# A selective-scan block on 8 cores: xi loaded two steps ahead, and another end

## Chip, cores and metric

The kernel runs on the 8 cores of one Trainium2 chip, each with two of the 16 images and no traffic between cores. The time is the device time of the slowest core, in microseconds (us). PE is TensorE, DVE is VectorE, ACT is ScalarE, POOL is GpSimd and SP is SyncE, which here only starts DMAs. A core has 16 DMA engines.

## What is computed

For each image x of 128 channels and 64x64 pixels, in fp32:

```python
h  = silu(depthwise3x3(conv1x1(x, fc1_w) + fc1_b, dw_w) + dw_b)      # 256 channels
xi, z = split(conv1x1(h, in_proj_w) + in_proj_b)                     # 256 and 256
xi = silu(xi)
# for both directions k over the 4096 tokens (k = 1 runs backwards), per channel c and state n of 16:
dt, B, C = split(x_proj_w[k] @ xi)                                   # ranks 16, 16, 16
dt = softplus(dt_proj_w[k] @ dt + dt_proj_b[k])
h[n] = h[n] * exp(dt * A[k, c, n]) + dt * xi * B[n]                  # along the tokens
y  += sum_n h[n] * C[n] + Ds[k] * xi
y  = layernorm(y) * norm_w + norm_b                                  # over channels
y  = conv1x1(y * silu(z), out_proj_w) + out_proj_b
out = conv1x1(layernorm2(y), fc2_w) + fc2_b + x
```

## The kernel before, in words

**Steps.** An image's 4096 tokens are cut into 8 stretches ("windows") of 512. A step is one window in one direction: 2 images x 2 directions x 8 windows are 32 steps, 0 to 31. A step has 16 slots, one for each state n, and each engine has its own program over these slots, written out by hand; semaphores join the engines, and each engine takes its instructions strictly in order.

**One state.** For state n, ACT makes decay = exp(dt * A) (`decays`, L1025), DVE makes u = dtx * B (L1327) into PSUM and runs the scan over 512 tokens, twice, for the two halves of the 256 channels (L1334), POOL multiplies h by C (hc, L1446), and PE turns hc to tokens-by-channels and adds it into `y_bank` (L600 from `add_y`, three slots later). decay, h and hc are rings of four, so a scan waits for hc of four states before. For a few states of a step (`exchanged`) POOL makes u instead (L1433) and ACT puts the decay into PSUM (L1045). The rows of B and C for two states at a time come by DMA to all partitions (`bc_rows`, 1 MB, started by ACT at even slots).

**Preparing the next step.** In step s, PE computes the 48 low ranks of window s + 1 from xi (`low_ranks`, L634, slot 1) into `pre_bank`; ACT copies them out (L977, slot 2) and sends B and C to DRAM; PE and ACT make dt (slots 3 to 5), POOL the sum and dt * xi (slots 8 to 11). `low_ranks` waits for s_xi_in, which counts the DMAs of xi and of the three weights of a direction (low_w, dt_w, dt_b), and for ACT to have emptied `pre_bank` of the half window projected before it (`silu_xi_z`, L939, slot 0).

**Where xi comes from.** Half windows of 256 tokens go through convolution and in_proj once ("pre" work, up to two in a step, until step 20), and xi and z go to DRAM. For the first 8 steps xi is taken from SBUF; for step s + 1 from 8 on, SP loads the window into one of two xi buffers (`load_window`, L507 to L519) as the first thing of its step s, and reloads the three weights with it, each time. SP's order in a step: load_window, load_z, load_x, the halo rows for the next convolution, the stores of finished half windows (L497, L499), and last `store_out`, which waits for a result that comes at slot 12.

**After a window's second direction** (steps 8 to 16 and 24 to 31) follow, one and two steps behind ("post1", stretch p1, and "post2", stretch p2): y out of PSUM (`total_y`, slot 2), sums for the layer norm, inverse root on POOL (L1400, L1403), `normalize` on ACT (L1118), turn to channels on PE (`turn1`), `affine1` on ACT (L1070), `gate` with z on POOL (L1411), `out_proj` on PE (L697, L698), copy, second norm, `turn2`, `copy_ot` (L1090), `fc2` (L715 adds x, L720), `finish_out` (L1065) and the store (L541). The 16 stretches of a core are 0 to 15. After step 31, stretch 14 still has the second gate and all from out_proj on ahead of it, and stretch 15 everything; the code behind `walk(step)` does both, a whole stretch at a time on each engine.

## Time and profile before

| | us |
|---|---|
| median of 3 runs (1861.37, 1863.85, 1871.79) | 1863.85 |
| the profiled execution | 1861.65 |
| its span, on core 2, the slowest | 1859.9 |
| spans of the other cores | 1849.0 to 1854.8 |

The profile is of core 2 where no other is named. Its page gives busy times by engine, a chain of waits and the costliest groups of instructions; the trace answers by stage, by line and in order of time. "Idle before" is the time in which an engine stood still ahead of an instruction, with what ended it behind the arrow; "issue" means that nothing in the profile shows it. x2, x4 behind a row count instructions, and an fp32 matmul counts as two, a transpose as one. PEclk is the share of 2.4 GHz that was granted to PE.

### The profile page before, as it was taken

What the parts mean: (1) busy time and instruction counts of PE and PEld (TensorE: products, weight loads), DVE (VectorE), ACT (ScalarE), POOL (GpSimd) and SP (SyncE); (2) the same over time, 40 slices, a digit from 0 to 9 for tenths busy, and PEclk for the clock granted to TensorE, in tenths of its full rate; (3) what the DMA queues carried; (4) which work ended last, traced back from release to release, by engine and by line L of the source; (5) the groups of instructions that cost most, each with busy time, mean ns of one, the idle gap of its engine ahead of it and who ended that gap; (6) DMA issues with size and microseconds to landing.
All of it is one profiled execution on the core that took longest, in us unless ns stands there. A gap on an engine that the chain in (4) does not pass through costs nothing. (4 is left out here: it accounts for less than half of the span.)

```text
span 1859.9 us, 22886 instructions; the slowest of 8 cores (1849.0 to 1859.9 us)
## 1 busy us (share of the span) xinstructions
PE 1421.1 (76%) x7012; PEld 1077.6 (58%) x7012; DVE 1724.8 (93%) x1968; ACT 1350.7 (73%) x2500; POOL 1640.9 (88%) x830
## 2 busy tenths in 40 slices
PE   5899998887778877787877777866666776776665
PEld 4687776675566655565655655644444554554553
DVE  1779999999999989999999999999999999999991
ACT  2777788887677788887878767675555678777763
POOL 0388999999999999998999999999999999999982
PEclk9988889998788899998989888776656687887786
DMA  3654555566564565655656455554455445564431
GB/s 85 204 155 186 180 187 185 167 193 208 192 202 169 170 207 162 208 184 174 211 188 199 165 186 205 187 184 172 164 177 199 157 169 195 189 202 175 169 129 34
DMA packets 111646, 328.90 MB, mean 177 GB/s; under 512 B 44982, under 2 KB 62608, under 8 KB 78756
## 3 DMA queue, kind: packets, MB, share of 16 engines
q10 hardware_dynamic: 38912, 270.55, 42.2%
q1 hardware_dynamic: 72612, 56.90, 10.7%
q8 instruction: 55, 0.90, 0.2%
q14 instruction: 67, 0.55, 0.1%
HBM read 304.35 MB, written 23.07 MB: 176 GB/s over the span
## 5 line engine op out<-in xcount | busy, mean ns | idle before, releaser
L1446 POOL TENSOR_TENSOR hc<-h,bc_rows 128x1024 f32<-128x1024 f32 x512 | 1203.7, 2365 | 163.1 <-DVE h L1334 138.4
L1334 DVE TENSOR_TENSOR_SCAN h<-decay,carry,u_bank 128x512 f32<-128x512 f32 x726 | 886.4, 1263 | 3.6 <-ACT carry L1039 3.6
L600 PE MATMUL y_bank<-ident,hc 128*128 128x128 f32 x4096 | 663.5, 318 | 245.0 <-POOL hc L1446 216.3
L600 PEld LDWEIGHTS y_bank<-ident,hc 128*128 128x128 f32 x4096 | 560.4, 165 | 414.7 <-POOL hc L1446 314.6
L1025 ACT ACTIVATE decay<-dt,A 128x512 f32<-128x512 f32 x836 | 554.0, 715 | 114.7 <-DVE h L1334 88.1
L1327 DVE TENSOR_TENSOR u_bank<-dtx_bank,bc_rows 128x512 f32<-128x512 f32 x836 | 531.4, 681 | 1.7 <-ACT dtx_bank L999 1.7
L1334 DVE TENSOR_TENSOR_SCAN h<-u_bank,carry,decay 128x512 f32<-128x512 f32 x170 | 207.6, 1263 | 22.2 <-issue 15.2
L1433 POOL TENSOR_TENSOR decay<-dtx,bc_rows 128x1024 f32<-128x1024 f32 x94 | 222.6, 2368 | 2.3 <-DMA bc_rows<-bc_scratch 2.3
L1045 ACT ACTIVATE u_bank<-dt,A 128x512 f32<-128x512 f32 x188 | 128.0, 688 | 90.6 <-DVE h L1334 89.9
L610 PE MATMUL post_bank<-x_halo,conv_w 128*128 128x256 f32 x504 | 136.4, 422 | 14.4 <-ACT xi L939 11.4
L1334 DVE TENSOR_TENSOR_SCAN h<-decay,u_bank 128x512 f32<-128x512 f32 x110 | 127.7, 1202 | 11.6 <-ACT carry L1039 11.1
L610 PE MATMUL pre_bank<-x_halo,conv_w 128*128 128x256 f32 x504 | 128.3, 397 | 2.4 <-DMA x_halo<-in_x 2.4
L634 PE MATMUL pre_bank<-xi,low_w 128*48 128x512 f32 x128 | 84.1, 794 | 56.3 <-DMA dt_b<-in_dt_b 31.0
L610 PEld LDWEIGHTS post_bank<-x_halo,conv_w 128*128 128x128 f32 x504 | 102.9, 214 | 30.2 <-issue 15.7
L610 PEld LDWEIGHTS pre_bank<-x_halo,conv_w 128*128 128x128 f32 x504 | 96.1, 202 | 15.5 <-DMA x_halo<-in_x 3.5
L644 PE MATMUL pre_bank<-low_rows,dt_w 16*128 16x512 f32 x126 | 86.7, 773 | 4.0 <-ACT dt_lin L1008 4.0
L1007 ACT ACTIVATE dt_exp<-pre_bank,dt_b 128x512 f32<-128x512 f32 x63 | 43.4, 689 | 57.8 <-PE pre_bank L644 57.6
L1428 POOL TENSOR_TENSOR dtx<-dt,xi 128x512 f32<-128x512 f32 x62 | 79.4, 1281 | 0.0
L1418 POOL TENSOR_TENSOR dt<-dt_exp,dt_lin 128x512 f32<-128x512 f32 x62 | 79.3, 1278 | 0.0
L600 PE MATMUL post_bank<-ident,o 128*128 128x128 f32 x116 | 27.2, 380 | 59.5 <-ACT o L1118 57.8
L634 PEld LDWEIGHTS pre_bank<-xi,low_w 128*48 128x48 f32 x128 | 16.5, 153 | 95.0 <-issue 57.2
L697 PE MATMUL post_bank<-out_w,gated 128*128 128x256 f32 x232 | 65.1, 409 | 4.5 <-ACT o L1082 4.3
(163 smaller groups left out, 1529.5 us busy)
## 6 DMA issues: line engine op xcount, KB each, us to landing
bc_rows<-bc_scratch ACTq DMA_DIRECT2D x256, 1024.0 KB, 5.2
xi<-xi_scratch SPq DMA_DIRECT2D x24, 512.0 KB, 6.1
z_in<-z_scratch SPq DMA_DIRECT2D x16, 512.0 KB, 6.1
z_scratch<-z_out SPq DMA_DIRECT2D x29, 256.0 KB, 6.0
xi_scratch<-xi SPq DMA_DIRECT2D x16, 256.0 KB, 3.0
xi_scratch<-xi_out SPq DMA_DIRECT2D x16, 256.0 KB, 5.9
x_in<-in_x SPq DMA_DIRECT2D x16, 256.0 KB, 6.7
out<-result SPq DMA_DIRECT2D x16, 256.0 KB, 2.1
```

The source lines that it names most:

```text
L600: return mm(out, in_, ident[:, :], is_transpose=True, start=start, stop=True, skip_group_check=True)
L610: last = mm(out, conv_w[:, tap, a * P:(a + 1) * P], x_halo[par][:, dy:dy + ROWS, dx:dx + W], start=(tap == 0), stop=False)
L634: last = mm(pre_bank[0:LOW, :], low_w[:, c, :], xi[par][:, c, :], start=(c == 0), stop=(c == HALVES - 1))
L644: mm(pre_bank[:, :], dt_w[:, a * P:(a + 1) * P], low_rows[0:RANK, :], start=True, stop=True).then_inc(s_dtp, 1)
L1025: last = run(decay[:, n % RING, a, :], dt[s % 2][:, a, :], ACT.Exp, scale=A[:, s // WINS % DIRS, a, n:n + 1])
L1045: run(u_bank[a][:, :], dt[s % 2][:, a, :], ACT.Exp, scale=A[:, s // WINS % DIRS, a, n:n + 1]).then_inc(s_sdecay, 1)
L1327: V.tensor_tensor(u_bank[a][:, :], dtx_bank[a][:, :], bc_rows[:, n % C_RING, 0, :], ALU.mult).then_inc(done, 1)
L1334: V.tensor_tensor_scan(h[:, n % RING, a, way], rows[0], rows[1], 0.0 if st.fresh else carry[:, n, a:a + 1], ALU.mult, ALU.add).then_inc(do ...
L1418: G.tensor_tensor(dt[par][:, a, :], dt_exp[:, a, :], dt_lin[:, a, :], ALU.add).then_inc(s_dt, 1)
L1428: G.tensor_tensor(dtx[:, a, :], dt[par][:, a, :], xi[par][:, a, :], ALU.mult).then_inc(s_dtx, 1)
L1433: G.tensor_tensor(decay[:, n % RING, :, :], dtx[:, :, :], bc_rows[:, n % C_RING, 0, :].rearrange("p (a n) -> p a n", a=1).broadcast_to((P, ...
L1446: G.tensor_tensor(hc[:, n % RING, :, :], h[:, n % RING, :, :], bc_rows[:, n % C_RING, 1, :].rearrange("p (a n) -> p a n", a=1).broadcast_t ...
```

## The change

- `load_window` is called for step s + 2, in SP's step s behind the stores of finished half windows and ahead of `store_out`. It waits for `low_ranks` of step s + 1 and for the `skip` of step s. The weights are loaded once for a direction (every 8 steps) instead of in every step, and `xi_in_count` counts accordingly.
- In step 31 stretch 14 is taken further: its squares at slot 6, inverse root at slot 7, normalize at 9, turn and affine at 10 and 11, gate at 10 and 11, out_proj at 12 and 13, copies with sums at 13 and 14, squares for the second norm at 15. Its second norm is summed by ACT and no longer by DVE. SP loads x and z of stretch 15 within the step.
- Stretch 15 goes another way: z is multiplied ahead by the norm's weight and bias on ACT (`gate_w`, `gate_b`); PE projects the bias part first (`base_end`); y stays in PSUM and is treated in two pairs of blocks, its statistics read from PSUM by DVE, the root by Ln and Exp on ACT, one pair normalized by ACT and the other by DVE; the turned pair is multiplied by `gate_w` on DVE and projected on top of the base; the second norm, fc2 and the store go by pairs too.

```diff
--- before.py
+++ after.py
 def xi_in_count(s):
-    return 48 if s < DIRECT else 48 + 64 * (s - DIRECT + 1)
+    return 48 * (s // WINS + 1) + 16 * max(s - DIRECT + 1, 0)
...
-SUMMED_BY_SCALAR = (range(IMAGES * WINS - 1), range(8, 14))
+SUMMED_BY_SCALAR = (range(IMAGES * WINS - 1), range(8, 15))
...
+        gate_w, gate_b = dt_lin, dt_exp
+        x_end = hidden[:, :, :].rearrange("p a n -> p (a n)")
+        o_end = yt
+        o_t_end = dt[0]
+        result_end = xi_out[:, :, :].rearrange("p a n -> p (a n)")
+        y_pairs = [y_bank[:, 2 * i:2 * i + 2, :] for i in range(2)]
...
-            def load_window(s1, b, k, win, par, skips=0):
+            def load_window(s1, b, k, win, skips):
 
                 src = xi_dram[b, :, :, win * WIN:(win + 1) * WIN]
-                stored = 16 * (b * PRES + 2 * win + 2)
-
-
                 wait(sp, s_skip, skips)
-                wait(sp, s_xi_st, stored)
-                wait(sp, s_dtx, 2 * (s1 - 1))
-                wait(sp, s_low, s1 - 1)
-                wait(sp, s_lin, 2 * s1)
-                sp.dma_start(xi[par][:, :, :], src).then_inc(s_xi_in, 16)
-                load_directions_weights(k)
+                wait(sp, s_xi_st, 16 * (b * PRES + 2 * win + 2))
+                wait(sp, s_dtx, HALVES * (s1 - 1))
+                wait(sp, s_low, s1)
+                if s1 % WINS == 0:
+                    wait(sp, s_lin, HALVES * s1)
+                    load_directions_weights(k)
+                sp.dma_start(xi[s1 % 2][:, :, :], src).then_inc(s_xi_in, 16)
...
                 b, k, w, s = st.b, st.k, st.w, st.s
-                skips = b * WINS + k * w
-                if not st.last and s + 1 >= DIRECT:
-                    k1, w1 = divmod((s + 1) % STEPS, WINS)
-                    load_window(s + 1, (s + 1) // STEPS, k1, w1 if k1 == 0 else WINS - 1 - w1, (s + 1) % 2, skips)
                 if st.post1:
...
+                s2 = s + 2
+                if DIRECT <= s2 < IMAGES * STEPS:
+                    b2, k2, w2 = s2 // STEPS, s2 // WINS % DIRS, s2 % WINS
+                    load_window(s2, b2, k2, w2 if k2 == 0 else WINS - 1 - w2, b * WINS + k * (w + 1))
+                if st.last:
+                    sp.dma_start(x_end, x_flat[IMAGES - 1, :, 0:WIN]).then_inc(s_x_end, 16)
+                    load_z(st.p1 + 1, IMAGES - 1, 0)
                 if st.post2:
                     store_out(st.p2, st.p2 // WINS, WINS - 1 - st.p2 % WINS)
+                if st.last:
+                    load_x(st.p1, IMAGES - 1, 1)
...
-            load_z(end - 1, IMAGES - 1, 0)
-            for p in (end - 2, end - 1):
-                load_x(p, IMAGES - 1, end - 1 - p)
-            for p in (end - 2, end - 1):
-                store_out(p, IMAGES - 1, end - 1 - p)
+            store_out(end - 2, IMAGES - 1, 1)
+            sp.wait_ge(s_res_end, 1)
+            sp.dma_start(out_flat[IMAGES - 1, :, 0:HALF], result_end[:, 0:HALF]).then_inc(s_out_st, 16)
+            sp.wait_ge(s_res_end, 2)
+            sp.dma_start(out_flat[IMAGES - 1, :, HALF:WIN], result_end[:, HALF:WIN]).then_inc(s_out_st, 16)
...
@@ PE, in the steps @@
-                    if st.post1:
+                    if st.last:
+                        if n in (10, 11):
+                            turn1(st.p1, n - 10, pre_bank)
+                        if n == 12:
+                            pe.wait_ge(s_g, 2 * st.p1 + 2)
+                            for j in (0, 1):
+                                out_proj(st.p1, j, pre_bank)
+                        if n == 13:
+                            pe.wait_ge(s_res, st.p2 + 1)
+                            for j in (2, 3):
+                                out_proj(st.p1, j)
+                    elif st.post1:
...
@@ PE, after the steps @@
+            def base_end(i):
+                if i == 0:
+                    pe.wait_ge(s_gate_w, 4)
+                    pe.wait_ge(s_u0, plain_before(s_end * STATES))
+                for j in (2 * i, 2 * i + 1):
+                    out = dtx_bank[i][:, j % 2 * INNER:(j % 2 + 1) * INNER]
+                    for c in range(HALVES):
+                        mm(out, gate_b[:, c, j * P:(j + 1) * P], out_w[:, c, :], start=(j % 2 == 0 and c == 0), stop=False,
+                           skip_group_check=True)
+                    mm(out, ones[:, :], split_w[:, INNER:2 * INNER], start=False, stop=True, skip_group_check=True)
...
+            for i in range(2):
+                base_end(i)
             for a in range(HALVES):
...
+                turn2(end - 2, a, (pre_bank, post_bank)[a])
+            for i in range(2):
+                turn_end(0, i, yt, u_bank[i])
+            for i in range(2):
+                out_proj_end(i)
+            pe.wait_ge(s_ot, 2 * (end - 2) + 2)
+            add_x(end - 2, pre_bank)
+            fc2(end - 2, pre_bank)
+            pe.wait_ge(s_x_end, 16)
+            for i in range(2):
+                mm(u_bank[i][:, 0:HALF], ident[:, :], x_end[:, i * HALF:(i + 1) * HALF], start=True, stop=False)
+            for i in range(2):
+                turn_end(1, i, o_end, (z_banks[0], z_banks[1])[i])
+            for i in range(2):
+                fc2_end(i)
...
@@ ACT, in the steps @@
+                    if st.last:
+                        if n == 6:
+                            sum_squares(0, yt, st.p1)
+                        if n == 9:
+                            normalize(0, yt, st.p1)
+                        if n in (13, 14):
+                            copy_o(st.p1, n - 13, (pre_bank, post_bank)[n - 13])
+                        if n == 15:
+                            sum_squares(1, o, st.p1)
...
+                    if st.last and n in (10, 11):
+                        affine1(st.p1, n - 10, pre_bank)
...
@@ ACT, after the steps @@
+            act.wait_ge(s_z_in, 16 * end)
+            for a in range(HALVES):
+                run(gate_b[:, a, :], z_in[:, a, :], ACT.Copy, scale=norm1_b[:, a:a + 1]).then_inc(s_gate_w, 1)
+            for a in range(HALVES):
+                run(gate_w[:, a, :], z_in[:, a, :], ACT.Copy, scale=norm1_w[:, a:a + 1]).then_inc(s_gate_w, 1)
+            normalize(1, o, end - 2)
...
+            for i in range(2):
+                pair_root(0, i)
+            normalize_end(0, 0, y_pairs[0], yt)
+            for a in range(HALVES):
+                copy_ot(end - 2, a, (pre_bank, post_bank)[a])
+            pair_root(1, 0)
+            normalize_end(1, 0, dtx_bank[0].rearrange("p (j n) -> p j n", j=2), o_end)
+            pair_root(1, 1)
+            finish_out(end - 2, pre_bank)
+            act.wait_ge(s_turn_end[1], 1)
+            nc.scalar.copy(o_t_end[:, :, 0:HALF], z_banks[0].rearrange("p (a n) -> p a n", a=HALVES)).then_inc(s_ot_end[0], 1)
+            for i in range(2):
+                act.wait_ge(s_fc_end, i + 1)
+                run(result_end[:, i * HALF:(i + 1) * HALF], u_bank[i][:, 0:HALF], ACT.Identity,
+                    bias=fc2_b[:, 0:1]).then_inc(s_res_end, 1)
...
@@ DVE, after the steps @@
+            dve.wait_ge(s_y, IMAGES * STEPS * STATES)
...
+            for i in range(2):
+                pair_norm(0, i, y_pairs[i])
+            for i in range(2):
+                pair_shift(0, i)
+            normalize_last(0, y_pairs[1], yt)
+            for i in range(2):
+                tok = slice(i * HALF, (i + 1) * HALF)
+                dve.wait_ge(s_turn_end[0], i + 1)
...
+                V.tensor_tensor(gated[:, :, tok], u_bank[i].rearrange("p (a n) -> p a n", a=HALVES), gate_w[:, :, tok],
+                                ALU.mult).then_inc(s_gated_end, 1)
...
+            for i in range(2):
+                dve.wait_ge(s_op_end, i + 1)
+                pair_norm(1, i, dtx_bank[i].rearrange("p (j n) -> p j n", j=2))
+                pair_shift(1, i)
+            normalize_last(1, dtx_bank[1].rearrange("p (j n) -> p j n", j=2), o_end)
...
@@ POOL, in the steps @@
-                    if st.post1 and n == 10:
+                    if st.post1 and n == (7 if st.last else 10):
                         inverse_root(0, st.p1)
...
-                    if st.post1 and n == 14:
+                    if st.last and n in (10, 11):
+                        gate(st.p1, n - 10)
+                    elif st.post1 and not st.last and n == 14:
                         gate(st.p1, 0)
...
@@ POOL, after the steps @@
-            gate(end - 2, 1)
-            inverse_root(0, end - 1)
             inverse_root(1, end - 2)
-            gate(end - 1, 0)
-            gate(end - 1, 1)
-            inverse_root(1, end - 1)
```

The helpers named there are short: `turn_end` turns the four 128x128 pieces of a pair after `normalize_end` or `normalize_last`; `out_proj_end` has four matmuls for each pair; `fc2_end` two of 256 columns; `pair_norm` two statistics and two aggregates on DVE; `pair_root` one Ln and one Exp of 128x2 on ACT; `pair_shift` one instruction of 128x2 on DVE; `normalize_end` two activations of 128x256 from PSUM; `normalize_last` the same on DVE.

## Rows read from the trace of the kernel before

**Rows 1.** Page, part 1: busy time, share of the span and instructions of each engine.
```profile
PE 1421.1 (76%) x7012; PEld 1077.6 (58%) x7012; DVE 1724.8 (93%) x1968; ACT 1350.7 (73%) x2500; POOL 1640.9 (88%) x830
```

**Rows 2.** Stages of core 2: stretch, length, busy of each engine, clock, DMA share.
```profile
core 2: us, PE busy (x) PEld busy (x) DVE busy (x) ACT busy (x) POOL busy (x), PEclk, DMA share, GB/s
59.60:234.90 175.30, 162.82 (x778) 129.08 (x777) 161.37 (x180) 139.40 (x219) 139.80 (x66) 0.83 0.54 180
665.00:1069.00 404.00, 317.65 (x1687) 237.56 (x1688) 380.34 (x459) 326.43 (x631) 378.72 (x202) 0.92 0.57 188
1069.00:1382.00 313.00, 220.40 (x988) 165.25 (x987) 311.80 (x337) 197.94 (x328) 307.30 (x145) 0.70 0.52 182
1761.00:1814.00 53.00, 34.44 (x192) 27.94 (x193) 53.00 (x58) 32.19 (x77) 47.92 (x26) 0.79 0.36 130
1814.00:1860.00 46.00, 25.91 (x88) 16.53 (x86) 5.29 (x25) 15.70 (x31) 9.77 (x11) 0.69 0.10 34
```

**Rows 3.** The same view, steps 11 to 17 of core 3, steps 0 to 2 of core 0.
```profile
665.40:1057.80 392.40, 321.05 (x1696) 241.11 (x1696) 380.20 (x459) 326.34 (x631) 380.02 (x204) 0.92 0.60 193
...
59.30:228.30 169.00, 145.14 (x779) 115.26 (x778) 161.01 (x181) 139.75 (x219) 139.75 (x66) 0.96 0.59 186
```

**Rows 4.** Timeline around step 14: start us, us, engine, line, what, idle before.
```profile
829.40 0.57 SPq L518 DMA_DIRECT2D xi<-xi_scratch  x1
...
842.18 3.62 PE L634 MATMUL pre_bank<-xi,low_w 128*48 128x512 f32 x4 [6.28 <-DMA dt_b<-in_dt_b]
...
854.36 2.46 DVE L1334 TENSOR_TENSOR_SCAN h<-u_bank,carry,decay 128x512 f32<-128x512 f32 x2 [3.94 <-issue]
```

**Rows 5.** Who waited for low_ranks, steps 11 to 17: core 2, core 3 (us, times).
```profile
  ACT low_rows L977: 11.7, 5
...
  ACT low_rows L977: 1.0, 2
```

**Rows 6.** Timeline, a load issued early, and low_ranks that uses it.
```profile
1136.61 0.57 SPq L518 DMA_DIRECT2D xi<-xi_scratch  x1
...
1174.45 1.92 PE L634 MATMUL pre_bank<-xi,low_w 128*48 128x512 f32 x4 [1.20 <-ACT xi_out L939]
```

**Rows 7.** Timeline of step 31.
```profile
1794.65 2.06 ACT L1118 ACTIVATE o<-o,shift,rstd 128x256 f32<-128x256 f32 x4
...
1804.53 2.44 DVE L1334 TENSOR_TENSOR_SCAN h<-decay,carry,u_bank 128x512 f32<-128x512 f32 x2
...
1807.13 0.78 ACT L1070 ACTIVATE gated<-post_bank,norm_b,norm_w 128x512 f32<-128x512 f32 x1 [0.75 <-PE post_bank L600]
...
1811.61 2.44 DVE L1334 TENSOR_TENSOR_SCAN h<-decay,carry,u_bank 128x512 f32<-128x512 f32 x2
...
1814.13 2.35 POOL L1446 TENSOR_TENSOR hc<-h,bc_rows 128x1024 f32<-128x1024 f32 x1
```

**Rows 8.** Timeline of the end, after the last scan.
```profile
1816.53 1.97 PE L600 MATMUL y_bank<-ident,hc 128*128 128x128 f32 x8 [1.71 <-POOL hc L1446]
...
1818.29 1.89 PE L697 MATMUL post_bank<-out_w,gated 128*128 128x256 f32 x4
...
1820.13 1.03 PE L697 MATMUL post_bank<-out_w,gated 128*128 128x256 f32 x4
...
1844.06 1.88 PE L720 MATMUL post_bank<-o_t,fc_w 128*128 128x512 f32 x4
...
1852.83 3.78 PE L720 MATMUL u_bank<-o_t,fc_w 128*128 128x512 f32 x4 [0.68 <-ACT o_t L1090]
...
1856.65 0.69 ACT L1065 ACTIVATE result<-u_bank,fc_b 128x512 f32<-128x512 f32 x1 [3.87 <-PE u_bank L720]
1857.36 0.34 SPq L541 DMA_DIRECT2D out<-result  x1
```

**Rows 9.** Groups by shape, DVE and ACT, the end: busy us, mean ns of one.
```profile
L1311 DVE BATCH_NORM_STATS2 stats<-yt 128x6 f32<-128x256 f32 x4 | 1.4, 413 | 8.8 <-ACT yt L1058 8.8
L1318 DVE BATCH_NORM_AGGREGATE moments<-stats 128x2 f32<-128x6 f32 x12 | 1.1, 157 | 0.1
...
L1110 ACT ACTIVATE var_eps<-moments,eps 128x4 f32<-128x4 f32 x3 | 0.9, 289 | 0.8 <-DVE moments L1318 0.8
```

**Rows 10.** Page, part 6: DMA issues, KB each, median us to landing.
```profile
xi<-xi_scratch SPq DMA_DIRECT2D x24, 512.0 KB, 6.1
```

127 lines of the change are left out of this document (78 added, 49 removed).

## The prediction, made before the change was run

> **What bounds the kernel now.** The page's busy shares come first: VectorE (DVE) is busy for 93% of the span, GpSimd (POOL) for 88% [rows 1]. So the question is where DVE idles, and the table of stages answers it. Over steps 11 to 17 of the profiled core, core 2, DVE idles 404.00 - 380.34 = 23.7 us; over steps 18 to 23 only 313.00 - 311.80 = 1.2 us; in step 31, the last, nothing; and after the last scan come 46 us in which it works 5.3 us [rows 2]. The change is in two of these stages, the 23.7 and the 46.
>
> Why steps 11 to 17 idle is read in the timeline of step 14. SP issues the load of the next xi at 829.40, and three weight loads behind it. PE's low_ranks (L634) is held for 6.28 us and starts at 842.18, when the last of them, dt_b, has landed. ACT works in the order of its program and stands at the copy of that result (L977); its decays come late, and DVE waits 3.94 us at 854.36 [rows 4]. Over the seven steps ACT stood at that copy for 11.7 us on core 2 and 1.0 us on core 3 [rows 5], and core 3's DVE idled 392.40 - 380.20 = 12.2 us [rows 3]. Where core 2's load was issued early, at 1136.61, low_ranks ran 38 us later and was held for 1.20 us, by ACT's emptying of the same PSUM bank and by no DMA [rows 6].
>
> **xi two steps ahead.** Of the 24 loads from DRAM 12 were early already (windows 8 to 11 and 20 to 27). The other 12 (windows 12 to 19 and 28 to 31) move by most of a step: from behind store_out of the step before their own to a place ahead of store_out, two steps before their own. There SP now waits for skip of the running step (slot 4 of 16) and for its low_ranks (slot 1). Queued behind on SP is store_out, whose result comes at slot 12, then the next step's loads: none becomes late. The load lands more than half a step ahead of its use. The 21 repeated loads of each of the three weights go; SP is no bound, and I cost that at nothing.
>
> The gain: low_ranks still waits for ACT's emptying of the bank, so the idle time falls to what core 3 has, not to zero: 23.7 - 12.2 = 11.5 us on core 2. Ends: 0, if something else is as late for ACT, and 13.5, if the late loads that core 3 too had (1.0 us at the copy) and their sequels go. What the change does not touch is the start: core 2 takes 175.3 us for its first three steps at a clock of 0.83, core 0 takes 169.0 at 0.96 [rows 2, 3]. A run in which no core starts like core 2 would be 6 us faster.
>
> **Stretch 14 inside the last step.** Its turns, gating, projection and sums (8 transposes, 16 matmuls of out_proj, 4 of the bias, two gates, four copies with sums, four squares) come into step 31, where DVE has no idle time to give. I follow it in the clock of before. ACT's normalize of stretch 13 starts at 1794.65 and takes 2.06 [rows 7]; that of stretch 14 now follows at once, as POOL has taken its inverse root at slot 7: 1798.8. Four transposes 1.0 (half of the eight at half clock, 1.97 [rows 8]), affine 0.78 [rows 7], decays of state 13 and a copy (three passes like the affine at most, 2.0), the second affine 0.78: 1803.4. POOL's first gate waits for that, with hc of states 11 to 15 queued behind it. An hc takes 2.35 [rows 7], a gate, half as many elements, 1.2: two gates and five hc, 14.2, end at 1817.6, against 1814.13 + 2.35 = 1816.5 before. DVE's scan 15 starts at 1811.61 and needs hc 11, done at 1806.9; its scan 13 starts at 1804.53 [rows 7] and needs those decays, done at 1801.9. So 2.6 us are to spare at the decays and 4.7 at POOL; beyond these each us late costs DVE one. Price of the step: 1.1 us, at its end.
>
> **The end.** The last scan ends at 1811.61 + 2.44 = 1814.05 [rows 7], the span at 1859.9: 45.8 us. Now:
> - y complete: hc 15 at 1817.6, its eight transposes 1.97 [rows 8]: 1819.6.
> - Base projections of the last stretch, put ahead of all else on PE: 16 matmuls of 256 columns, four for 1.89 at half clock and 1.03 at the full one [rows 8]; one four at half and three at full, 5.0: 1824.6. Eight transposes of stretch 14, 1.97: 1826.5. Beside it DVE's statistics (0.41 and 0.16 for a block [rows 9]), ACT's normalize of stretch 14 (2.06), roots and the new normalization, done about 1824, hide behind PE. Without that cover the base would cost nothing, and the turns would come at 1824.
> - Turn of the first pair 0.9, gated product 0.8, out_proj on top of the base 1.3: 1829.5. Statistics of that pair 1.1, Ln and Exp, shift: 1831.5. DVE goes on with the second pair: 1834.4.
> - PE meanwhile adds the second pair (1830.6), x and fc2 of stretch 14 (2.8, fc2 alone 1.88 [rows 8]) and x of the last stretch (0.9): 1834.3. So PE and DVE arrive together. Turns of two pairs 1.4, a copy 0.7, fc2 of the second pair behind the first's 1.0, result of half a stretch 0.5 (0.69 for a whole one [rows 8]): 1838.0.
> - From the issue of the last store to the end 1859.9 - 1857.36 = 2.5 [rows 8]: 1840.5, which is 26.4 us after the last scan.
>
> Gain: 45.8 - 26.4 = 19.4. Not in the trace of before: Ln and Exp of 128x2 (nearest 0.29, 128x4 [rows 9]; between 0.1 and 0.6, I take 0.3), DVE's normalization of 128x256 from PSUM (nearest 0.41, the statistics of that size; between 0.3 and 0.7, I take 0.4), statistics from PSUM (between 0.3 and 0.8, taken as 0.41). Each stands in line twice at most: -1 to +3 us. The large bound is the clock. The granted clock of this stretch was 0.69 [rows 2], and the same four matmuls of fc2 took 1.88 us in one place and 3.78 in the other [rows 8]. All at half: base, turns, out_proj, x and fc2 are 10 us later together, and the gain is 9.4. All at full, with PE no longer last: 23.
>
> **Sum.** 1861.65 (the profiled execution: span 1859.9 and 1.8 around it) - 11.5 - 19.4 = 1830.7. The median of the runs shown is 2.2 us above that execution and the highest 10; I add nothing for it, as loads that come late by chance are what goes.
>
> **Rivals.**
> (a) Half clock at the end, or the gate in step 31 so late that hc 15 slips: 1861.65 - 11.5 - 9.4 = 1840.8. For: the 0.69. Against: from 1798 on PE has more to do than before.
> (b) The stall of steps 11 to 17 only changes its name, ACT's emptying or PE's queue ending it: 1861.65 - 19.4 = 1842.2. For: core 3 still idles 12 us. Against: rows 4 and 6 side by side.
> (c) Slower: the 12 moved loads now travel beside z, x and the halo rows and delay bc_rows, and DVE stalls on the rows of B. An xi load takes 6.1 us to land [rows 10]. To undo the 30.9 and lose another 9.3 DVE must wait 40.2 / 12 = 3.4 us for each moved load: 1871. Against: six steps with the early load idle 1.2 us together [rows 2].
> (d) The load isn't earlier, SP being held at its new waits, and the end gains little by its new order: 1858 to 1864.
>
> On (c) the Trainium skill has a rule (page DMA: Bandwidth & Descriptors, section Issuing engines are not separate DMA queues): transfers started by different engines run on the same 16 DMA engines and interleave. By that rule xi does take from bc_rows at its new place, and (c) would be a matter of degree; steps 18 to 23, with a DMA share of 0.52 and the early load among them, show that degree as nothing that DVE feels.
>
> **Numbers.** Forecast 1830.7 with 0.72, its own range 1822 to 1837; (a) 0.11; (b) 0.09; (c) 0.04; (d) 0.04. About 0.5%, 9 us, is what a measurement of this kernel can tell from no change. Faster by more: forecast, (a), (b) and a little of (d), 0.93; within it 0.03; slower 0.04. The range runs from 1819 (a start like core 0's, 6 less, and the better end, 4 less, with 2 of margin) to 1841, which takes in (a).
>
> **What would show it.** Right: low_ranks of steps 11 to 17 released by ACT and never by a DMA; DVE idle there for 10 to 13 us on every core; no idle time of DVE in step 31; hc 15 ending 3 to 6 us after the last scan; 24 to 29 us from the last scan to the end, with PE's base among what ends last. Wrong: DVE waiting in steps 9 to 19 for bc_rows, or for ACT as long as before; DVE stopped in step 31 behind hc 11 or the decays of state 13; an end of more than 33 us.

## The result and the profile after

The changed kernel took 1837.5 us (median of four runs, 1836.2 to 1842.9) against 1867.8 for the kernel before (four runs, 1861.4 to 1872.9): a ratio of 0.985, 95% interval 0.982 to 0.989. The forecast was 1830.7 with a range of 1819 to 1841, so the time lies in that range and 6.8 us above the forecast. It is 0.5 us above the forecast's own range, which ended at 1837, and nearer to rival (a) (1840.8) and rival (b) (1842.2) than to the forecast: the time alone does not decide between them, the stages do. The profiled execution took 1836.69 us; core 2 is again the slowest, with a span of 1834.7.

Busy time by engine, from the page of the changed kernel, answers [rows 1]:

```profile
PE 1442.0 (79%) x7034; PEld 1098.3 (60%) x7034; DVE 1728.3 (94%) x1971; ACT 1350.8 (74%) x2513; POOL 1634.9 (89%) x824
```

The table of stages of core 2, steps 0 to 2, 11 to 17, 18 to 23, step 31 and the end, answers [rows 2]:

```profile
core 2: us, PE busy (x) PEld busy (x) DVE busy (x) ACT busy (x) POOL busy (x), PEclk, DMA share, GB/s
59.40:237.00 177.60, 168.66 (x782) 134.22 (x782) 161.60 (x180) 139.48 (x219) 139.65 (x66) 0.80 0.63 176
669.10:1065.20 396.10, 322.13 (x1696) 240.16 (x1696) 380.20 (x459) 327.43 (x632) 379.41 (x203) 0.92 0.61 190
1065.20:1379.00 313.80, 216.40 (x978) 162.61 (x978) 311.90 (x338) 197.93 (x327) 307.30 (x145) 0.70 0.54 181
1757.80:1811.00 53.20, 37.58 (x206) 30.86 (x206) 53.17 (x59) 36.36 (x95) 48.20 (x27) 0.78 0.42 154
1811.00:1834.70 23.70, 17.88 (x94) 13.81 (x94) 8.46 (x27) 11.67 (x27) 4.63 (x4) 1.00 0.06 22
```

Every row of this kind gives the stretch (from and to, in us), its length, the busy time of PE, of PE's weight loads (PEld), of DVE, ACT and POOL, and then the granted clock, the share in which the DMA engines were busy, and GB/s.

DVE's idle time in steps 11 to 17 is 396.10 - 380.20 = 15.9 us (23.7 before, 12.2 forecast), step 31 still has none, and the end is 23.7 us long (45.8 before, 26.4 forecast) at a granted clock of 1.00 instead of 0.69. The first three steps took 2.3 us longer than before, at 0.80.

Who held low_ranks (L658) in steps 11 to 17, core 2, which answers [rows 5]:

```profile
its engine sat idle before it (us, times) until:
  ACT xi_out L1011: 27.5, 14
  issue: 4.8, 14
who waited for it (us, times):
```

No DMA holds it any more and nobody waits for it: the stall that the change went for is gone. But another has grown: the wait for the halo rows of the input. The same seven steps, first of the kernel before and then of the changed one (us and times that they were waited for, PE and PEld together, and how long the loads took):

```profile
  DMA x_halo<-in_x: 5.9, 5
...
DMA to landing us min/median/max: 3.9/7.7/11.1
```

```profile
  DMA x_halo<-in_x: 22.5, 11
...
DMA to landing us min/median/max: 3.3/9.6/13.0
```

The timeline of step 14 shows where it leads, beside [rows 4]. It is the step with the longest landing of the halo rows (13.0 us), and the only one of the seven in which the weights are loaded, for the direction that starts with step 16:

```profile
838.13 1.92 PE L658 MATMUL pre_bank<-xi,low_w 128*48 128x512 f32 x4 [1.51 <-ACT xi_out L1011]
...
849.28 0.57 SPq L547 DMA_DIRECT2D z_in<-z_scratch  x1
849.89 0.60 SPq L554 DMA_DIRECT2D x_in<-in_x  x1
850.53 1.03 SPq L510 DMA_DIRECT2D x_halo<-in_x  x2
...
854.56 2.35 SPq L524 DMA_DIRECT2D low_w<-in_low_w  x1
...
858.06 1.47 SPq L526 DMA_DIRECT2D dt_b<-in_dt_b  x1
...
859.57 0.60 SPq L538 DMA_DIRECT2D xi<-xi_scratch  x1
...
864.09 3.78 PE L634 MATMUL pre_bank<-x_halo,conv_w 128*128 128x256 f32 x8 [3.04 <-DMA x_halo<-in_x]
...
877.41 0.59 ACT L1162 COPY o_t<-post_bank 128x512 f32<-128x512 f32 x1 [2.37 <-PE post_bank L624]
...
888.51 0.19 ACT L1111 COPY carry<-h 128x4 f32<-128x4 f32 x1
888.83 2.45 DVE L1436 TENSOR_TENSOR_SCAN h<-decay,carry,u_bank 128x512 f32<-128x512 f32 x2 [2.21 <-ACT carry L1111]
```

SP issues z, x, the halo rows, two stores, the three weights and then the moved xi in one burst of 11 us. The convolution waits 3.04 us for its rows, and then runs at a granted clock of 0.62 (864 to 872 us), eight matmuls in 3.78 us where eight later ones take 1.89. PE's next transposes, which stand behind it, come late, and ACT waits 2.37 us for their result. From there ACT is busy almost without a gap up to its copy of the carry at 888.51, and DVE waits 2.21 us for that copy, late in the step, where before it waited early. The place of this wait is not new: 0.4 to 0.7 us were lost there in single steps of the kernel before too.

The end, after the last scan (which ends at 1810.97), beside [rows 8]:

```profile
1814.52 1.09 PE L624 MATMUL y_bank<-ident,hc 128*128 128x128 f32 x8 [1.21 <-POOL hc L1591]
...
1815.45 1.03 PE L941 MATMUL dtx_bank<-out_w,dt_exp 128*128 128x256 f32 x4
...
1819.02 1.00 DVE L1505 TENSOR_SCALAR yt<-y_bank,rstd,shift 128x256 f32<-128x256 f32 x2
...
1820.24 1.04 PE L624 MATMUL u_bank<-ident,yt 128*128 128x128 f32 x8
...
1821.62 3.72 PE L960 MATMUL dtx_bank<-out_w,gated 128*128 128x256 f32 x16 [0.35 <-DVE gated L1525]
...
1829.89 1.99 PE L969 MATMUL u_bank<-dt,fc_w 128*128 128x256 f32 x8 [0.24 <-ACT dt L1360]
...
1832.42 0.33 SPq L612 DMA_DIRECT2D out<-xi_out  x1
```

Every four matmuls of 256 columns take 1.03 us or less, the figure of the full clock in [rows 8]. DVE's normalization ends at 1820.02, PE's work ahead of the turns at 1820.4.

### The profile page after: what moved, and what is told of

Read it like the earlier page. It is cut to its first block, busy times and chain, and to the rows that moved or that the text cites. A ratio compares the mean times of both kernels' runs of the same rounds, so it can differ in the third digit from the quotient of the medians.

```text
span 1834.7 us, 22875 instructions; the slowest of 8 cores (1822.7 to 1834.7 us)
## 1 busy us (share of the span) xinstructions
PE 1442.0 (79%) x7034; PEld 1098.3 (60%) x7034; DVE 1728.3 (94%) x1971; ACT 1350.8 (74%) x2513; POOL 1634.9 (89%) x824
## 3 DMA queue, kind: packets, MB, share of 16 engines
q1 hardware_dynamic: 63348, 55.50, 10.8%
## 4 chain that ended last, share of the span: by engine, by line
POOL 26%; issue 23%; DVE 20%; PE 16%; ACT 11%; DMA 2%; ACTq 1%; DVEq 0%; SPq 0%; POOLq 0%
POOL hc L1591 17%; DVE h L1436 14%; DVE u_bank L1429 5%; PE post_bank L634 5%; PE y_bank L624 5%; POOL decay L1578 4%; ACT decay L1097 3%; POOL dt L1563 2%; POOL dtx L1573 2%; ACT gated L1172 1%; PE pre_bank L668 1%; ACT u_bank L1117 1%; PE pre_bank L658 1%; PE u_bank L634 1%; DMA decay<-in_edge_rows 1%
## 5 line engine op out<-in xcount | busy, mean ns | idle before, releaser
L624 PE MATMUL y_bank<-ident,hc 128*128 128x128 f32 x4096 | 675.3, 321 | 248.5 <-POOL hc L1591 215.3
L624 PEld LDWEIGHTS y_bank<-ident,hc 128*128 128x128 f32 x4096 | 570.6, 166 | 421.5 <-POOL hc L1591 305.8
L1578 POOL TENSOR_TENSOR decay<-dtx,bc_rows 128x1024 f32<-128x1024 f32 x94 | 222.1, 2362 | 12.8 <-DMA bc_rows<-bc_scratch 12.5
L1436 DVE TENSOR_TENSOR_SCAN h<-u_bank,carry,decay 128x512 f32<-128x512 f32 x170 | 207.9, 1267 | 18.0 <-issue 13.3
L634 PE MATMUL post_bank<-x_halo,conv_w 128*128 128x256 f32 x504 | 141.8, 436 | 6.7 <-ACT xi L1011 5.6
L1436 DVE TENSOR_TENSOR_SCAN h<-decay,u_bank 128x512 f32<-128x512 f32 x110 | 127.9, 1207 | 13.7 <-ACT carry L1111 12.3
L634 PE MATMUL pre_bank<-x_halo,conv_w 128*128 128x256 f32 x504 | 129.3, 399 | 10.2 <-DMA x_halo<-in_x 10.2
L634 PEld LDWEIGHTS post_bank<-x_halo,conv_w 128*128 128x128 f32 x504 | 106.5, 221 | 23.7 <-issue 8.2
L634 PEld LDWEIGHTS pre_bank<-x_halo,conv_w 128*128 128x128 f32 x504 | 96.1, 202 | 24.5 <-DMA x_halo<-in_x 12.3
L658 PE MATMUL pre_bank<-xi,low_w 128*48 128x512 f32 x128 | 75.0, 717 | 32.4 <-ACT xi_out L1011 26.4
L668 PE MATMUL pre_bank<-low_rows,dt_w 16*128 16x512 f32 x126 | 93.1, 826 | 2.5 <-ACT dt_lin L1080 2.3
L647 PE MATMUL pre_bank<-hidden,in_w 128*128 128x256 f32 x224 | 66.5, 451 | 0.0
L1071 ACT COPY dtx_bank<-dtx 128x512 f32<-128x512 f32 x64 | 36.8, 589 | 39.6 <-DVE u_bank L1429 36.8
```

The source lines that it names most:

```text
L624: return mm(out, in_, ident[:, :], is_transpose=True, start=start, stop=True, skip_group_check=True)
L634: last = mm(out, conv_w[:, tap, a * P:(a + 1) * P], x_halo[par][:, dy:dy + ROWS, dx:dx + W], start=(tap == 0), stop=False)
L658: last = mm(pre_bank[0:LOW, :], low_w[:, c, :], xi[par][:, c, :], start=(c == 0), stop=(c == HALVES - 1))
L668: mm(pre_bank[:, :], dt_w[:, a * P:(a + 1) * P], low_rows[0:RANK, :], start=True, stop=True).then_inc(s_dtp, 1)
L1436: V.tensor_tensor_scan(h[:, n % RING, a, way], rows[0], rows[1], 0.0 if st.fresh else carry[:, n, a:a + 1], ALU.mult, ALU.add).then_inc(do ...
L1578: G.tensor_tensor(decay[:, n % RING, :, :], dtx[:, :, :], bc_rows[:, n % C_RING, 0, :].rearrange("p (a n) -> p a n", a=1).broadcast_to((P, ...
```

## The experiments

Times are medians; ratios are to the kernel before, timed beside each of them, with 95% intervals. Its median moved between 1862.8 and 1867.8 us from one such group to the next. Idle is DVE's idle time in steps 11 to 17, end the time from the last scan to the end of the span, both as mean and (range) over the eight cores of the one profiled execution.

| kernel | time, us | ratio | idle, us | end, us |
|---|---|---|---|---|
| before | 1867.8 | 1 | 21.0 (12.2 to 24.6) | 46.1 (44.3 to 48.5) |
| changed | 1837.5 | 0.985 (0.982 to 0.989) | 14.7 (12.4 to 20.0) | 25.4 (23.7 to 28.0) |
| changed, again | 1836.6 | 0.985 (0.982 to 0.988) | 14.4 (11.8 to 17.9) | 24.4 (23.8 to 24.7) |
| new end only | 1841.7 | 0.987 (0.981 to 0.992) | 15.8 (11.9 to 21.4) | 25.3 (23.8 to 26.4) |
| xi ahead only | 1855.5 | 0.996 (0.994 to 0.999) | 12.9 (10.4 to 16.4) | 45.7 (44.9 to 46.2) |
| xi at slot 9 | 1830.0 | 0.981 (0.975 to 0.988) | 13.9 (11.7 to 16.5) | 24.5 (23.6 to 26.5) |
| weights each step | 1834.7 | 0.984 (0.978 to 0.990) | 13.6 (11.9 to 16.9) | 24.8 (24.2 to 26.0) |
| halo rows first | 1837.9 | 0.985 (0.983 to 0.987) | 12.8 (10.5 to 16.6) | 25.7 (24.4 to 27.8) |
| halo first, slot 9 | 1837.5 | 0.984 (0.983 to 0.986) | 13.3 (11.8 to 16.1) | 25.1 (23.7 to 26.6) |
| last stretch whole | 1858.4 | 0.995 (0.993 to 0.997) | 13.9 | 41.5 (39.7 to 43.5) |
| base left out | 1835.9, one run | | 13.4 | 25.5 (24.7 to 26.2) |
| last hc on DVE | 1833.3 | 0.983 (0.981 to 0.985) | 13.7 | 24.4 (22.8 to 28.1) |
| whole, y first | 1849.4, one run | | 14.1 | 40.4 (39.0 to 41.9) |
| whole, PE filled | 1847.6, one run | | 14.5 | 37.6 (36.5 to 38.4) |

**Each half of the change alone.** In the first run the new end stands with xi loaded as in the kernel before, at the start of SP's step; in the second xi is two steps ahead and the end is that of the kernel before. The first one's edit:

```diff
+                if not st.last and s + 1 >= DIRECT:
+                    k1, w1 = divmod((s + 1) % STEPS, WINS)
+                    load_window(s + 1, (s + 1) // STEPS, k1, w1 if k1 == 0 else WINS - 1 - w1, (s + 1) % 2, skips)
...
-                    load_window(s2, b2, k2, w2 if k2 == 0 else WINS - 1 - w2, b * WINS + k * (w + 1))
```

> The new end and stretch 14 in step 31, but xi and the three weights loaded as before, one step ahead. If the two parts of the change add up: the end after the last scan is as short as in the changed kernel (23.7 us on core 2 there, 45.8 before), DVE idles 19 to 24 us in steps 11 to 17 on most cores with PE's low_ranks released by dt_b, PE waits little for the halo rows (0 to 3 us), and the time is about 22 us under the kernel before, 4 to 8 above the changed one. Rival: the earlier xi gives the slowest core nothing, since its stall only moved to other loads; then this kernel takes the changed one's time within 3 us.

> xi two steps ahead, the old end. If the parts add up: 45 to 46 us after the last scan, 5 to 9 us under the kernel before; DVE idles 12 to 20 us in steps 11 to 17, low_ranks is never released by a DMA. If the moved load delays the other transfers of its place, PE waits for the halo rows there for 5 to 12 us on about half of the cores, as in the changed kernel; if those waits belong to the new end or to chance, 0 to 3 us as before.

The end by itself is worth 21.1 us (1862.8 to 1841.7), xi by itself 7.2 (1862.8 to 1855.5), together 28.3, against the 30.3 and 31.0 that the whole change gave in its two groups of runs. So the halves add up within the 5 us by which the median of the kernel before differs between those groups. Without xi ahead PE waits for dt_b up to 22 us on a core in steps 11 to 17; with it, on no core.

Two expectations were met in part. With the new end alone three cores idle 19 us or more, where most were expected to, and two have no wait for dt_b at all: the late weights are a matter of the single execution. So the idle time falls by 8.1 us with the old end (21.0 to 12.9) and by 1.1 beside the new end (15.8 to 14.7), with one profiled execution for each figure. With xi ahead alone PE waits for the halo rows 5.3 to 7.2 us on three cores, and with the new end alone 3.0 at most: it is the moved load that delays them, and not the new end.

**Where the moved load stands.** On top of the changed kernel, xi is issued only once dt of the next step is ready:

```diff
                 wait(sp, s_low, s1)
+                wait(sp, s_dt, HALVES * s1)
```

> The changed kernel with one more wait: xi for step s + 2 is loaded only after dt of step s + 1 is summed (slot 9 of step s, about 12 us later), behind the burst of z, x, halo rows and stores. It still lands some 20 us ahead of its use. If the load delays the halo rows and bc_rows because it travels with them: PE's wait for the halo rows in steps 11 to 17 falls from 10 us on core 2 (and 5 to 12 on cores 0, 4, 7) to 3 at most, DVE's idle time there to 10 to 12.5 us on every core, and the time is 2 to 5 us under the changed kernel. If place doesn't matter: idle time of 12 to 20 us and the changed kernel's time within 2 us.

Half of that came. PE's waits for x_halo fell from 12.3 us on the worst core to 5.6, POOL's for bc_rows from 12.8 to 4.0; but four cores still idled 15 to 16.5 us. The median is the lowest of all; halo rows first with the same wait was at 1837.5 in another group of runs, so I don't count those 7 us as this edit's.

**The weights in each step.**

```diff
-                if s1 % WINS == 0:
-                    wait(sp, s_lin, HALVES * s1)
-                    load_directions_weights(k)
+                wait(sp, s_lin, HALVES * s1)
+                load_directions_weights(k)
```

> The changed kernel, but with the three weights loaded again in every step, ahead of xi at its new place. The prediction cost their removal at nothing: the changed kernel's time within 2 us, idle time of DVE in steps 11 to 17 12 to 20 us. Rival: their many small pieces hold up the queue: PE waits longer for the halo rows (over 12 us on half of the cores), DVE idles 3 us more or above, and the time is 3 to 8 us longer.

An idle time of 13.6 us beside 14.7 and 14.4, and 1834.7 us: the 21 loads of each weight that the change takes away were worth nothing measurable. The rival's longer waits for the halo rows did come on some cores (13.8 us at most, 5.9 in the mean against 4.6 and 4.7), but DVE did not idle longer for it.

**The halo rows first.** In SP's step, one load moved:

```diff
+                if st.late is not None:
+                    pre_in(st.late)
                 if st.post1:
                     load_z(st.p1, st.p1 // WINS, st.p1_window)
...
-                if st.late is not None:
-                    pre_in(st.late)
```

> The changed kernel once more, as the standard for the runs beside it. Both theories: its median within 1830 to 1843 us, DVE idle in steps 11 to 17 of 12 to 20 us by core, and on the cores above 13.5 us PE's convolution waiting 5 us or more for x_halo. After the last scan 23.5 to 28 us.

> The changed kernel with one thing moved: the halo rows of a step's later unit are issued first in the step on SP, ahead of the loads of z and x. Theory: what is left of the idle time of steps 11 to 17 above its floor (11.5 us) is the moved xi load, which shares the DMA engines with the burst of loads in which the halo rows stood last; issued at the start of the step they land some 10 us before the convolution wants them. So PE's wait for x_halo in steps 11 to 17 falls from up to 12 us to under 2 us on every core, the late carries on ACT go with it, and DVE's idle time there is 11.5 to 12.5 us on every core (mean now 14.5): 2 to 3 us of the median, up to 8 on the worst core. Rival: the halo wait hides behind something else that is late there too (bc_rows on POOL, ACT's queue), and the idle time stays at 12 to 20 us although the wait for x_halo is gone. Second rival: the halo rows put in front delay z, and the gate and the blocks behind it come later: idle above 16 us on most cores.

> The halo rows first, and xi two steps ahead issued from slot 9 on (behind dt of the next step) instead of in the burst. Theory: with the halo rows early the place of the xi load no longer matters, so this is within 1.5 us of the halo rows alone in DVE's idle time of steps 11 to 17 (11.5 to 12.5 us on every core), and the waits of POOL for bc_rows, up to 13 us a core with the load in the burst, fall below 4 us. Rival: the waits for bc_rows cost by themselves, and then this kernel is 2 us or more below the one with the halo rows alone.

The halo rows now land in 4.4 to 4.9 us (median of cores 0 and 1) and nobody waits for them, on any core. The mean idle time is 12.8 us against 14.7 and 14.4, and three cores have 10.5 to 10.8. But it is not 12 on every core, and the clock is mixed into the fall. Cores 0 to 3 of this run stood at a third clock level, 0.81 of the full one, through most of these steps (granted clock 0.78 to 0.79 from 660 to 1050 us on cores 0, 2 and 3, where core 2 of the changed kernel has 0.92 in these steps). Cores 0 and 2 of "xi ahead only", whose halo rows stand at the old place, were at that level too and idled 10.4 and 10.5 us. So what the halo rows' place gives is not shown; other runs that leave these steps as in the changed kernel spread from 13.4 to 14.7 us. On core 1 of this run, with 16.6 us, the wait has moved to bc_rows (who waited for the rows of B and C in steps 11 to 17, and how long the loads took):

```profile
  POOL decay L1578: 9.5, 4
...
DMA to landing us min/median/max: 4.7/6.5/15.5
```

On core 0, with 10.6 us, no row of that view names a DMA, and the slowest landing was 10.6 us. With xi at slot 9 as well no core waits over 3.2 us for bc_rows, yet one idles 16.1: its waits end at ACT's copy of the carry, with no DMA named behind it. TensorE's clock is behind it. This is step 12 of that core (core 5), at a granted clock of 0.69 from 760 to 771 us, and then step 12 of core 1 of the same run, at 1.00 from 753.9 to 765 us:

```profile
762.06 1.08 PE L625 MATMUL post_bank<-ident,o 128*128 128x128 f32 x4 [3.12 <-ACT o L1191]
...
764.64 1.91 PE L635 MATMUL pre_bank<-x_halo,conv_w 128*128 128x256 f32 x4
...
767.66 0.59 ACT L1163 COPY o_t<-post_bank 128x512 f32<-128x512 f32 x1 [2.57 <-PE post_bank L625]
...
776.80 2.45 DVE L1437 TENSOR_TENSOR_SCAN h<-decay,carry,u_bank 128x512 f32<-128x512 f32 x2 [1.69 <-ACT carry L1112]
```

```profile
755.00 0.63 PE L625 MATMUL post_bank<-ident,o 128*128 128x128 f32 x4 [3.27 <-ACT o L1191]
...
756.34 1.03 PE L635 MATMUL pre_bank<-x_halo,conv_w 128*128 128x256 f32 x4
...
757.95 0.59 ACT L1163 COPY o_t<-post_bank 128x512 f32<-128x512 f32 x1
```

At the half clock PE's transposes and the piece of the convolution before them take about twice as long, ACT waits 2.57 us for them, and its copy of the carry is 1.69 us late; on core 1 the same copies wait for nothing. In steps 11 to 14 of the fourteen traces here every core with a granted clock of 0.69 to 0.71 from 35 to 46 us into the step has a late carry of 1.5 to 1.75 us (22 of 22). At 1.00 there is none in 199 cases of 214. PE had waited as long before on both cores (3.12 and 3.27 us), so what let the clock fall on one and not on the other is open.

**What the two parts of the end earn.** The last stretch is finished whole, in the old way, with the last but one still inside the last step. What the text calls the new way of the last stretch is several things at once: two pairs of blocks, y left in PSUM, the roots on ACT, the gate on DVE, the base ahead. On PE, behind the last add_y:

```diff
-            for i in range(2):
-                base_end(i)
...
+            for a in range(HALVES):
+                turn1(end - 1, a, dtx_bank[a])
+            for j in range(BLOCKS):
+                out_proj(end - 1, j, u_bank[j // 2])
...
+            fc2(end - 1, u_bank[0])
```

> The changed kernel with the last stretch finished whole as before (y copied out of PSUM, statistics by four blocks, POOL's root, gate on POOL, projection without a base, one store), but with the last but one stretch still gated and projected inside the last step. Worked out from the end of the kernel before: y complete 4.65 us after the last scan (hc of the last state 3.5, eight transposes 1.15), copied 1 us, then 9.7 us to the end of the second affine, 2.6 of gates, 3 of projection and copy, and about 14.5 from there to the end: 35.5 us (33 to 38) against 45.8 before and 23.7 to 26 after. So theory: of the 22 us which the new end gives, some 10 are the last but one stretch out of the way and some 12 the pairs of blocks; the time is 8 to 13 us above the changed kernel's. Rival: the last but one stretch ran beside the last one's chain already and took only POOL's root and ACT's normalization from it, 3.3 us; then 41 to 43 us and 16 to 19 us above.

> As the run with the last stretch whole, but ACT copies y out of PSUM ahead of normalizing the stretch before, and PE adds x and projects the stretch before behind the last stretch's projection, as in the kernel before. That run's 41.5 us from the last scan to the end (39.7 to 43.5) hold 2.3 us in which y stood complete and ACT normalized the other stretch, and PE at the half clock. Theory: 38 to 40 us, so the last but one stretch out of the way earns 6 to 8 us of the 22 and the pairs the rest. Rival: the order doesn't matter since ACT's work only moves, 41 to 42 us.

> As the run beside it with y first, and six matmuls of 128x512 more on PE, into banks that are written anew afterwards, in the stretches where PE would wait: two each ahead of the first transposes, of the projection and of the second transposes. They change no result. Theory: a part of what the pairs earn is the clock: with PE busy through the end the granted clock stays above 0.9, the projection's matmuls and the last fc2 take half the time that they took in the run with the last stretch whole (0.26 and 0.47 us each instead of 0.48 and 0.94), and the end is 3 to 5 us shorter than beside it. Rival: the clock isn't a matter of PE's work in these stretches; the matmuls then stay at the half clock, take 2 us each, and the end is as long as beside it or longer.

The first expectation missed: 41.5 us is the rival's number, and the time is 21.8 us above the changed kernel's beside it (1836.6), more than even the rival's 16 to 19. With y copied first, as the old end did, it is 40.4, between theory and rival. So the last but one stretch out of the way earns 46.1 - 40.4 = 5.7 us, and the new way of the last stretch 40.4 - 24.4 (or 25.4) = 15 to 16; no run has the two pairs without the rest of it. The third run says how much of that is TensorE's clock. Stretches of core 5 in the run with y first, where PE waits between its pieces of work:

```profile
1816.20:1821.20 5.00, 2.34 (x10) 1.45 (x9) 0.00 (x0) 2.86 (x5) 0.04 (x1) 0.50 0.00 0
1821.20:1826.20 5.00, 2.79 (x8) 1.88 (x7) 0.00 (x0) 1.74 (x3) 2.48 (x2) 0.50 0.00 0
1826.20:1831.20 5.00, 5.00 (x17) 3.53 (x16) 0.00 (x0) 0.97 (x2) 0.00 (x0) 0.66 0.00 0
```

and of core 5 in the run with PE filled, from the same distance behind the last scan on:

```profile
1813.70:1818.70 5.00, 4.32 (x10) 1.90 (x8) 0.00 (x0) 2.73 (x5) 0.01 (x1) 0.62 0.00 0
1818.70:1823.70 5.00, 4.31 (x17) 2.62 (x18) 0.00 (x0) 1.88 (x4) 2.49 (x2) 1.00 0.00 0
1823.70:1828.70 5.00, 5.00 (x19) 2.99 (x18) 1.79 (x8) 1.32 (x3) 0.00 (x0) 1.00 0.00 0
```

Work that computes nothing shortened the end by 2.8 us (3 to 5 expected; the clock was expected above 0.9 and is 0.62 at first): four matmuls of the projection took 1.03 us instead of 1.91. The last fc2, behind a wait that was not filled, still took 3.54 us for its four, the half clock. So the clock can account for these 2.8 us of the 15, and by an estimate for some 1.7 more in that fc2 (3.54 against 1.88 at the full clock in [rows 8]); that the rest is the shorter chain no run shows by itself.

**PE's base left out.**

```diff
             def base_end(i):
...
-                    for c in range(HALVES):
-                        mm(out, gate_b[:, c, j * P:(j + 1) * P], out_w[:, c, :], start=(j % 2 == 0 and c == 0), stop=False,
...
-                    mm(out, ones[:, :], split_w[:, INNER:2 * INNER], start=False, stop=True, skip_group_check=True)
```

> The changed kernel without base_end's twenty matmuls (the part of the last stretch's projection that comes from norm1_b, and the projection's bias, are missing from its output). In the changed kernel on core 2 the base ends at 1819.5 us and the eight transposes of the stretch before at 1820.4, while DVE's and ACT's normalization ends at 1820.0. Theory: PE is late by some 0.2 to 0.4 us only, so without the base the time from the last scan to the end falls by 0.2 to 0.6 us on cores at the full clock (24.4 to about 24.0), by up to 1.5 us on cores at 0.8. Rival: PE is what ends last through the base, and 2 us or more go. Second rival: the base also keeps PE busy, the clock falls without it, and the end becomes 2 us or more longer.

Without the base the output lacks the part that comes from norm1_b and the projection's bias. Twenty matmuls less, and the end is not shorter: 25.5 us in the mean, against 25.4 and 24.4 in the changed kernel's two profiles, of which the first has two cores at 28. The medians of the cores say more, 25.6 here and 24.6 and 24.4 there; but it is one execution of this kernel, and none of the changed one stands beside it. Core 1, before, at and behind the place where the base would be:

```profile
1805.30:1810.30 5.00, 3.30 (x17) 2.66 (x16) 0.04 (x1) 2.92 (x7) 4.86 (x4) 0.67 0.01 3
1810.30:1815.30 5.00, 2.52 (x17) 2.08 (x16) 3.22 (x12) 4.79 (x12) 0.06 (x1) 0.84 0.00 0
1815.30:1820.30 5.00, 5.00 (x15) 3.86 (x14) 1.55 (x3) 0.00 (x0) 0.00 (x0) 0.50 0.00 0
```

Where the changed kernel's out_proj ran at 1.00, it runs at 0.50 here and takes 5.87 us instead of 3.72. On seven of the eight cores it takes 4.5 to 5.9 us here; in the changed kernel it takes 3.72 on every core that is not at 0.81 in the end, and 4.49 on those. The direction is the second rival's, its size (2 us or more) is not. The base costs little at its place; taken away, it costs by the clock.

**The last product on DVE.**

On DVE, behind its last scan; POOL leaves this product out, and PE's last add_y waits for s_hc_end:

```diff
+            V.tensor_tensor(hc[:, (STATES - 1) % RING, :, :], h[:, (STATES - 1) % RING, :, :],
+                            bc_rows[:, (STATES - 1) % C_RING, 1, :].rearrange("p (a n) -> p a n", a=1).broadcast_to((P, HALVES, WIN)),
+                            ALU.mult).then_inc(s_hc_end, 1)
```

> The changed kernel with the product hc of the last state made by DVE (idle for 4.7 us there) beside POOL's product of the state before, instead of behind it. Theory: the time from the last scan to the last product falls from 3.5 to 4.2 us to 1.4 to 1.8 us, y is complete 1.2 us earlier (then PE's transposes of the last two states stand one behind the other), PE's base is late by a little more, and the end is 0.8 to 1.2 us shorter: 23.2 to 23.6 us on cores at the full clock instead of 24.4. The median moves by less than the spread of its runs. Rival: DVE and POOL slow each other when both read and write tiles of this size; then the product on DVE takes 2.3 us or POOL's becomes longer, and nothing is gained.

Five cores end 22.8 to 23.2 us after the last scan instead of 24.4, a little less than the theory's 23.2 to 23.6, though DVE took 2.93 us for the product, which was the rival's sign, and not 1.4 to 1.8 (core 1, timeline):

```profile
1802.96 6.99 POOL L1603 TENSOR_TENSOR hc<-h,bc_rows 128x1024 f32<-128x1024 f32 x3
...
1808.10 2.93 DVE L1518 TENSOR_TENSOR hc<-h,bc_rows 128x1024 f32<-128x1024 f32 x1
...
1810.01 2.18 PE L625 MATMUL y_bank<-ident,hc 128*128 128x128 f32 x16 [1.22 <-POOL hc L1603]
```

Two cores ended at 28 us, as cores 4 and 5 of the changed kernel did, at a granted clock of 0.81. At 1833.3 us this is 3 to 4 us below the changed kernel's time in other groups of runs, which can't be told from no difference.

## Why the prediction was right, and where its steps were off

The account on core 2, from profile to profile: forecast -30.9 us, measured -25.0. That the medians fell by 30.3, almost the forecast's gain, is partly luck: the median of the kernel before lies 6.2 us above its profiled execution, which the forecast started from and added nothing for. The difference of about 6 us is made up of four pieces: the start 3.7 longer, the stall 3.7 more than forecast, steps 7 to 10 and 18 to 23 together 1.5 longer, the end 2.7 shorter.

- **low_ranks released by ACT, never by a DMA:** so it was, and the weights were worth nothing.
- **The idle time falls to core 3's 12.2 us, 10 to 13 on every core:** missed. It is 15.9 on core 2 and 14.6 in the mean of 16 cores in two profiles. The floor itself, 12.2, was about right (12.4 to 12.5 on cores 3, 5 and 6 of the changed kernel), but not for the reason given, ACT's emptying of the bank: nobody waits for low_ranks any more. It is about 1 us in each step, some 3 us more in step 16, and late carries of 0.7 us.
- **The step that failed** in the idle time is "none becomes late", said of what stands behind the load on SP. I looked at SP's order, in which nothing is late, and not at the DMA engines, on which the 512 KB run beside the burst that is already under way: xi's own landing went from 7.6 to 14.5 us (median of core 2 in these steps), the halo rows' from 7.7 to 9.6, and PE's wait for them from 2.4 to 10.2. That is rival (c)'s mechanism, on the halo rows first and on bc_rows second, at a tenth of its price.
- **Against (c)** I had put steps 18 to 23. They load xi early and idle 1.2 us; but what halo rows they load are wanted only a step later. In the changed kernel those rows landed in 9.2 us instead of 4.1 there (median of core 2), and nobody waited for them, so these steps could not show the price.
- **What is left open of the idle time:** with the halo rows first nobody waits for them in steps 11 to 17 either, and the idle time is still 12.8: of the 2.4 us above the forecast's 12.2 that place explains a part that is not separated from the clock. The rest is waits for bc_rows and carries that are late by PE's half clock.
- By the rule of the Trainium skill that I weighed there (DMA: Bandwidth & Descriptors, section Issuing engines are not separate DMA queues) transfers that SP starts and transfers that ACT starts run on the same engines and interleave. The trace agrees with the rule and not with my discount of it: on core 2 the halo rows, started by SP, landed in 9.6 us instead of 7.7, and POOL's wait for bc_rows, started by ACT, went from 2.3 to 7.2 us.
- **The price of step 31, 1.1 us:** right. hc 15 ends 3.49 us after the last scan on core 2 (2.42 before; 3.5 to 4.2 on all cores), DVE is busy for 53.17 of 53.20 us.
- **The end:** its order was right, its size off by 2.7 us, in the term that I had called the large bound. I took half clock for y's transposes (1.97; they took 1.09), for a quarter of the base (5.0; 4.1) and for the transposes behind it (1.97; 1.04). All ran at the full clock on core 2, which makes the end 23.7 us, just below the 24 to 29 that were to be the sign; the other cores have 24.2 to 28.0. The unknown small ones came out inside their bounds: Ln and Exp 0.28 and 0.20, DVE's normalization 0.50 for a block, the statistics from PSUM 0.38.
- **PE's base among what ends last:** in the timeline it is, by 0.4 us. Without it, on cores whose transposes of y ran at the full clock, the turns of the first pair start 4.1 us after y is complete instead of 4.6, so it holds up about 0.5 us; and the end became longer by the median of the cores, not shorter.
- **The start, left out of the sum:** core 2 had the long start in both profiles, and a longer one in the second: from 252 to 375 us its granted clock was 0.81 instead of 0.94, and steps 0 to 6 took 392.6 us instead of 388.9. That is the 3.7. Two cores had the long start in the profile of the kernel before, four and six in the two of the changed one, two to eight in the others. The instructions of steps 0 to 5 are the same in both kernels; with one profile of the kernel before, chance is the likely cause, but it is not shown.

So the mechanism of both parts was as forecast and two of its sizes were not: the gain of the stall was 3.7 us too high, that of the end 2.7 too low, the start, which I had left out, was 3.7 too long and steps 7 to 10 and 18 to 23 another 1.5. That leaves the profiled execution 6 us above the forecast. Of the rivals (b) was true in part: two thirds of the forecast's gain in steps 11 to 17 came (7.8 us of 11.5 on core 2, 6.3 in the mean of the cores), and the rest went to another wait.

## What to carry to other kernels

When a load is moved off the critical path, ask what is in flight at its new place and who waits for that, in the stage that the load really goes to; a stage in which the waiter has a step to spare says nothing. When the end of a kernel is a chain through several engines, look first at how the last piece itself is done: its new way, in two parts and read straight from PSUM, earned 15 us here, the piece before it out of the way 6. And work that PE does while it would wait is not always to be saved: here the end was about 1 us longer without twenty matmuls, in one execution.

## What the runs showed of the hardware

TensorE's granted clock was not only full or half. In the first steps (90 to 210 us) of the profiles of the kernel before and of the changed one each core sat either near 0.96 or at 0.81 for the whole stretch, here core 2 and core 4 of the changed kernel:

```profile
90.00:210.00 120.00, 116.93 (x561) 92.94 (x560) 104.54 (x117) 94.19 (x147) 100.26 (x48) 0.81 0.59 165
...
90.00:210.00 120.00, 105.97 (x584) 85.44 (x583) 111.89 (x125) 101.59 (x158) 106.23 (x51) 0.96 0.59 173
```

PE is busy for 117 of 120 us at 0.81, so it is the bound there, and steps 0 to 6 of the two kernels take 388 to 393 us on such cores instead of 382 to 384. Cores come in pairs: 2 and 3 in the kernel before; 2, 3, 6 and 7 in the changed one; all eight with the halo rows first and xi at slot 9. The same level stands in the end of cores 4 and 5 of the changed kernel, whose end takes 28.0 and 27.7 us instead of 23.7 to 25.7 (core 4, five microseconds of it):

```profile
1803.40:1808.40 5.00, 4.42 (x34) 4.15 (x33) 0.04 (x1) 4.90 (x17) 5.00 (x3) 0.81 0.04 16
```

The Trainium skill (TensorE: Matmul & The Clock Gate, section Seeing it yourself) tells of such a third level, 13/16 of the full clock, as a current limit that takes a whole die. The level agrees, 0.81; that it takes a whole die does not: cores 2 and 3 of the changed kernel had it while 0 and 1 of the same die stood at 0.97.
